# A two-layer transformer on eight cores with the dummy matrix products behind the first transposes taken out

## Chip, cores and metric

The kernel runs on one Trainium2 chip, on all 8 NeuronCores at once, each on its own batch element. The metric is the device time of the slowest core, in microseconds (us). Engines are called by their short names: PE is TensorE, DVE is VectorE, ACT is ScalarE, POOL is GpSimd.

## What is computed

Each core takes one x of 512 tokens by 128 features (four tiles of 128 tokens) and runs four blocks, each of the form "x plus layer norm of block(layer norm of x)". Cut to what matters:

```python
x = x + _layernorm(_L0_attn_ref(_layernorm(x), ...))  # 16 heads of 8, window 128, and a latent branch; a gate mixes both; @ out_w
x = x + _layernorm(_L0_ffn_ref(_layernorm(x), ...))   # relu(x @ Wq1 + b1) @ Wq2 + b2, ternary weights, 512 hidden
x = x + _layernorm(_L1_attn_ref(_layernorm(x), ...))  # 16 heads of 64, causal, rope, rms norm of q and k
x = x + _layernorm(_L1_ffn_ref(_layernorm(x), ...))   # 8 experts of 512, the best 2 of each token weighted
```

All experts are computed for all tokens and weighted afterwards.

## The kernel before

The order of the work on every engine is written out by hand, one instruction stream for each engine, and the streams meet only through semaphores. No scheduler moves anything. Weights that have to be exact to more than bf16 are split into a high and a low bf16 part, so most products come in three passes (high by high, low by high, high by low).

PE's stream (the function under `@block.tensor`) goes through these stages. First come 20 warm-up products and the four transposes of the first norm (`turn_rows(0)`), then layer 0's attention with its windowed scores and its latents. When its values are turned back, the mix of local and remote values is made on DVE (`gate_in`, `gate_out`, last instruction at L1420), PE transposes the mix (L941) and multiplies it by `out_w`. DVE's `add_block` takes the statistics of the result (L1228), normalises, adds to x, and `norm_rows` and `take_means` make the next normalised x (L1248, L1268). PE turns that (`turn_rows`, L732), ACT copies it as bf16, DVE takes the low part (L1273), and the eight products of the first feed-forward layer follow, four for the high and four for the low part. ACT applies relu (L594), DVE splits the result (L1453, L1455), 32 small products make the second layer, and `add_block(5, 1)` with a second `norm_rows` leads to layer 1. There `project` makes q, k and v of a pair of heads, with DVE's first rotation at L1473. After eight pairs the output product of layer 1 ends, DVE and POOL make two more norms (L1228 to L1248 again), PE transposes (L1170), four gate products follow, and then the experts: `up(k)` with six products of 256 columns for each half tile, ACT's gelu and DVE's product behind each, and `down(n)` with twelve products of 128 columns. `up(k)` may run six halves ahead of the DVE product that frees its bank. The router's arithmetic (probabilities, compare, ranks, weights) stands on DVE between its products number 4 to 8.

`keep_clock_up(n, bk, weights, moving)` issues n products of the bf16 identity with columns of the mask table into a PSUM bank that nobody reads before it is written anew (banks 6 and 5 here). These are the dummy products. They show in the trace as `ps<-masks_b,ident_b` with 512 or 256 columns at L721, the line of the helper `mm`. (The attention's own masks use the same tiles, with 128 or 256 columns and, in layer 0, also 512.) `keep_clock_through(norm)` issues 8 dummies, waits for the statistics of one norm (`var_ready`), issues 4, waits for the next, and issues 3. A dummy waits for nothing, but all that stands behind it on PE waits for it.

Of the kernel before, what the change touches and what calls it, by code (L numbers as in the profile page):

```python
# [30 lines left out]
FC = FF // P  # L31
# [44 lines left out]
def build(nc, ins, out):  # L76
    ctx = ExitStack()
    with ctx:
        def sb(name, shape, dt=F32):
            return ctx.enter_context(nc.sbuf_tensor(name, shape, dt))  # L80
# [15 lines left out]
        ident_b = ident_b_t[:, :]  # L96
        masks_b = sb("masks_b", [P, 768], BF16)
# [17 lines left out]
        norm = sb("norm", [P, 3 * T * D])  # L115
# [94 lines left out]
        def bank(i, n=1):  # L210
            return ps[:, i, :] if n == 1 else ps[:, i:i + n, :].rearrange("p b n -> p (b n)")
# [128 lines left out]
        def _(pool):  # L340
            def split_chunk(k):
                kind, _, hi, lo = staged_chunk(k)
                pool.wait_ge(slot_loaded[k % 2], 16 * (k // 2 + 1))
                pool.wait_ge(high_loaded[kind], 16)
                if k == QKV_CHUNKS + DOWN_CHUNKS:
                    pool.wait_ge(b_tr, 2 * PAIRS)
                pool.tensor_tensor(lo, slots[k % 2], hi, ALU.subtract).then_inc(split, 1)
# [371 lines left out]
        def _(pe):  # L719
            def mm(o, l, r, start=True, stop=True):  # L720
                return pe.matmul(o, l, r, start=start, stop=stop, skip_group_check=True)  # L721

            def keep_clock_up(n, bk, weights, moving):

                for _ in range(n):
                    mm(bank(bk)[:, 0:moving.shape[-1]], weights, moving)

            def turn_rows(n):

                for t in range(T):  # L730
                    pe.wait_ge(xn_ready, T * n + t + 1)
                    last = pe.transpose(ps[:, 0, t * P:(t + 1) * P], xn[:, t, :], ident_f)  # L732
                last.then_inc(xnT_ps, 1)

            def bias_rows(bk, w):

                mm(rows_of(bk), onesf[0:1, :], w[0:1, :].unsqueeze(1).to_broadcast([1, T, D]), stop=False)
# [197 lines left out]

            pe.wait_ge(loaded["gate"], all_of["gate"])
            bias_rows(1, c["out_b"])
            keep_clock_up(8, 6, ident_b, masks_b[:, 0:512])
            pe.wait_ge(mix_ready, len(GATE_PARTS))
            for t in range(T):  # L940
                last = pe.transpose(ps[:, 4, t * P:(t + 1) * P], xn[:, t, :], ident_f)  # L941
# [4 lines left out]
            last.then_inc(y_ps, 1)  # L946

            def keep_clock_through(norm):

                for n, k in ((norm, 8), (norm + 1, 4)):
                    keep_clock_up(k, 6, ident_b, masks_b[:, 0:512])
                    pe.wait_ge(var_ready, n + 1)
                keep_clock_up(3, 6, ident_b, masks_b[:, 0:512])

            bias_rows(5, c["b2"])
            keep_clock_through(1)
            turn_rows(1)
            keep_clock_up(3, 6, ident_b, masks_b[:, 0:512])
            pe.wait_ge(quantized, 2)  # L960
            for part, ready, n in ((0, xnT_ready, 2), (1, xl_ready, 1)):
                pe.wait_ge(ready, n)
                for f in range(FC):
                    last = mm(bank(1 + f), ternary_b[:, 0, f * P:(f + 1) * P], xh[:, part, :], start=part == 0,
                              stop=part == 1)
                    if part:
                        last.then_inc(h_ps, 1)
            keep_clock_up(4, 6, ident_b, masks_b[:, 0:512])
            for f in range(FC):
                for part, ready in ((0, h0_hi), (1, h0_lo)):  # L970
                    pe.wait_ge(ready, f + 1)
                    for t in range(T):
                        last = mm(ps[:, 5, t * P:(t + 1) * P], h0[:, part, f, t * P:(t + 1) * P],
                                  ternary_b[:, 1, f * P:(f + 1) * P], start=False, stop=f == FC - 1 and part == 1)
                if f < FC - 1:
                    keep_clock_up(2, 6, ident_b, masks_b[:, 0:256])
            last.then_inc(y_ps, 1)

            keep_clock_through(3)  # L980
            turn_rows(2)
            keep_clock_up(3, 6, ident_b, masks_b[:, 0:512])
            pe.wait_ge(split, QKV_CHUNKS)
            pe.wait_ge(xnT_ready, 3)

# [177 lines left out]
            output(PAIRS - 1).then_inc(y_ps, 1)  # L1163

            keep_clock_up(32, 5, ident_b, masks_b[:, 0:512])
            pe.wait_ge(split, CHUNKS)
            for t in range(T):
                pe.wait_ge(em_ready, t + 1)
                last = pe.transpose(ps[:, 7, t * P:(t + 1) * P], em[:, t, :], ident_f)  # L1170
            last.then_inc(xmT_ps, 1)
            keep_clock_up(5, 5, ident_b, masks_b[:, 0:512])
            pe.wait_ge(xh_hi, 1)
            for t in range(T):
                last = mm(ps[:, 6, t * NE:(t + 1) * NE], xmT[:, t * P:(t + 1) * P], c["gate_w"][:, :])
# [550 lines left out]
```

## Time and profile before

| | us |
|---|---|
| median of 3 timed runs | 303.38 |
| lowest and highest | 303.27, 305.74 |
| profiled execution, span of its slowest core (core 6) | 308.5 |
| spans of its 8 cores | 300.9 to 308.5 |
| PE busy, share of the span | 275.7, 89% |
| DVE busy, share of the span | 204.1, 66% |

The profiled execution has no time of its own beside its spans. A busy PE counts the dummies too. "PEclk" is the clock that the throttle granted to PE, as a share of 2.4 GHz: 1.00 is 2.4 GHz, 0.50 is 1.2 GHz, and 0.81 lies between the two levels. In the timeline views a row gives start, length, engine, line, operation, output and inputs, number of instructions merged, and in brackets the idle time before it with what ended it.

### The profile page before, as it was taken

Reading aid. Unit: us, or ns where it says so; the run is one execution under the profiler, and the core shown is the slowest. Engines: PE = TensorE matmul, PEld = TensorE weight load, DVE = VectorE, ACT = ScalarE, POOL = GpSimd, SP = SyncE. Lnnn points to the kernel's source line nnn. Section 1 sums busy time; section 2 is a strip of 40 time slices with the busy share of each in tenths; the row PEclk is TensorE's granted clock in tenths of the full one; section 3 lists DMA queues with packets and bytes.
Section 4 is the critical chain, followed back from the end, with each engine's and each line's share of the span. In section 5 each row is a group of like instructions: output and inputs, shape, how many; then the busy total and the mean of one; then the engine's idle time right before and its main releaser. Section 6 shows DMA issues by size and latency. Waiting matters only on the chain.

```text
span 308.5 us, 7221 instructions; the slowest of 8 cores (300.9 to 308.5 us)
## 1 busy us (share of the span) xinstructions
PE 275.7 (89%) x2893; PEld 194.8 (63%) x2893; DVE 204.1 (66%) x477; ACT 173.2 (56%) x323; POOL 162.4 (53%) x148
## 2 busy tenths in 40 slices
PE   8799987999999877889999987999799999999980
PEld 3245654757445355656776765776647889999970
DVE  3846376426666857899999999565265965555555
ACT  1465944344223266899788787556106476666640
POOL 2444079960000069999878872576220565555651
PEclk9988888888668876888888898999999999999996
DMA  6999641017000000001102100255000000000001
GB/s 143 246 160 195 199 139 69 2 25 114 0 2 0 0 3 1 2 0 70 55 18 68 39 35 2 82 156 176 0 2 0 4 3 0 2 2 3 0 2 34
DMA packets 7473, 15.84 MB, mean 51 GB/s; under 512 B 2032, under 2 KB 4240, under 8 KB 7184
## 3 DMA queue, kind: packets, MB, share of 16 engines
q1 hardware_dynamic: 6576, 11.08, 12.4%
q0 software_dynamic: 432, 3.93, 7.6%
q8 instruction: 23, 0.38, 0.5%
q10 hardware_dynamic: 432, 0.37, 0.4%
q14 instruction: 10, 0.08, 0.1%
HBM read 19.05 MB, written 0.26 MB: 63 GB/s over the span
## 4 chain that ended last, share of the span: by engine, by line
PE 57%; DVE 20%; ACT 9%; issue 7%; POOL 4%; DMA 1%; POOLq 0%; DVEq 0%; ACTq 0%
PE ps L721 51%; DVE mxw L1497 4%; DVE region L1505 3%; ACT ps L651 2%; DVE bst L1228 1%; PE ps L1017 1%; DMA x<-in_x 1%; POOL region L471 1%; ACT region L650 1%; POOL rstd L352 1%; DVE gu_b L1473 1%; DVE region L1455 1%; DVE mxb L1306 1%; PE ps L873 1%; PE ps L1108 1%
## 5 line engine op out<-in xcount | busy, mean ns | idle before, releaser
L721 PE MATMUL ps<-masks_b,ident_b 128*128 128x128 bf16 (+2 forms) x295 | 62.7, 329 | 3.9 <-DVE mxb L1306 1.7
L721 PE MATMUL ps<-region 128*128 128x256 bf16 (+7 forms) x428 | 59.3, 312 | 5.2 <-DVE mxw L1497 3.9
L471 POOL TENSOR_TENSOR region<-stage,region 128x512 bf16<-128x512 f32 x32 | 37.0, 1162 | 32.0 <-ACT region L706 31.9
L721 PEld LDWEIGHTS ps<-masks_b,ident_b 128*128 128x128 bf16 x295 | 25.3, 105 | 34.3 <-issue 21.8
L721 PE MATMUL ps<-xh,gu_b 128*128 128x256 bf16 x384 | 46.6, 273 | 0.0
L1598 DVE TENSOR_TENSOR stage<-region,ps 128x256 f32<-128x256 f32 x64 | 26.2, 419 | 24.9 <-ACT region L712 24.8
L721 PEld LDWEIGHTS ps<-region 64*128 64x128 bf16 (+3 forms) x428 | 27.5, 104 | 23.4 <-issue 8.7
L721 PEld LDWEIGHTS ps<-xh,gu_b 128*128 128x128 bf16 x384 | 36.4, 98 | 3.7
L712 ACT ACTIVATE region<-ps 128x256 f32<-128x256 f32 x64 | 23.8, 384 | 18.0 <-PE ps L721 17.9
L1306 DVE TENSOR_REDUCE mxb<-ps 128x2 bf16<-128x512 f32 (+1 forms) x28 | 18.2, 686 | 19.9 <-PE ps L721 19.9
L1497 DVE TENSOR_REDUCE mxw<-ps 128x2 bf16<-128x1024 f32 (+3 forms) x32 | 25.6, 824 | 5.8 <-PE ps L721 5.5
L721 PE MATMUL ps<-down_b,region 128*128 128x128 bf16 x384 | 26.5, 219 | 2.0 <-POOL region L471 2.0
L1505 DVE TENSOR_TENSOR region<-ps,region 128x1024 bf16<-128x1024 f32 (+1 forms) x24 | 24.8, 1039 | 4.6 <-ACT ps L651 4.6
L650 ACT ACTIVATE region<-ps 128x1024 bf16<-128x1024 f32 (+1 forms) x24 | 21.2, 884 | 11.8 <-PE ps L721 11.2
L721 PEld LDWEIGHTS ps<-down_b,region 128*128 128x128 bf16 x384 | 23.7, 98 | 3.6 <-POOL region L471 3.1
L434 POOL TENSOR_TENSOR stage<-gu_b,csq 128x256 f32<-128x256 f32 x16 | 11.6, 728 | 26.9 <-ACT gu_b L607 26.9
L721 PE MATMUL ps<-wqkv_b,xh 128*128 128x128 bf16 x288 | 23.4, 243 | 2.0 <-DVE gu_b L1473 1.7
L721 PEld LDWEIGHTS ps<-wqkv_b,xh 128*128 128x128 bf16 x288 | 20.0, 110 | 4.5 <-DVE gu_b L1473 3.7
L706 ACT CAST region<-stage 128x512 bf16<-128x512 f32 x32 | 19.6, 613 | 3.4 <-DVE stage L1598 3.4
L651 ACT ACTIVATE ps<-ps 128x1024 f32<-128x1024 f32 (+1 forms) x24 | 21.2, 882 | 0.0
L447 POOL TENSOR_TENSOR gu_b<-gu_b,rinv 128x512 f32<-128x512 f32 x16 | 16.7, 1044 | 8.1 <-issue 5.9
L442 POOL TENSOR_TENSOR gu_b<-gu_b,stage 128x512 f32<-128x512 f32 x16 | 20.3, 1269 | 0.9
(201 smaller groups left out, 478.9 us busy)
## 6 DMA issues: line engine op xcount, KB each, us to landing
gu_b<-in_gu POOLq DMA_DIRECT2D x1, 2048.0 KB, 23.3
first_w<-in_gu SPq DMA_DIRECT2D x4, 512.0 KB, 3.6
stage<-in_gu SPq DMA_DIRECT2D x4, 512.0 KB, 3.9
stage<-in_wqkv SPq DMA_DIRECT2D x2, 512.0 KB, 14.2
first_w<-in_down SPq DMA_DIRECT2D x2, 512.0 KB, 4.2
stage<-in_down SPq DMA_DIRECT2D x2, 512.0 KB, 3.3
down_b<-in_down POOLq DMA_DIRECT2D x1, 1024.0 KB, 11.6
wqkv_b<-in_wqkv POOLq DMA_DIRECT2D x1, 768.0 KB, 10.8
```

The costliest lines, as they stand in the source:

```text
L442: pool.tensor_tensor(rot1[a], rot1[a], rot2[a], ALU.add).then_inc(b_z, 1)
L447: pool.tensor_tensor(zn[p % 2][a].rearrange("p (k d) -> p k d", d=HD1), rot1[a].rearrange("p (k d) -> p k d", d=HD1), rinv[:, a, :].unsque ...
L471: pool.tensor_tensor(h1[:, n % 4, 1, :], h1f[:, n % 4, :], h1[:, n % 4, 0, :], ALU.subtract)\
L650: act.activation(dst, src, ACT.Exp, scale=SCALE1).then_inc(e1, 1)
L651: act.activation(src, src, ACT.Exp, scale=SCALE1).then_inc(e1, 1)
L706: act.copy(h1[:, n % 4, 0, :], h1f[:, n % 4, :]).then_inc(h1_hi, 1)
L712: act.activation(gact[:, k % RING, :], ps[:, k % RING, 0:256], ACT.Gelu).then_inc(gelu_done, 1)
L721: return pe.matmul(o, l, r, start=start, stop=stop, skip_group_check=True)
L1306: dve.tensor_reduce(mxb[:, g, qb, 2 * half:2 * half + nh], bank(n % 2).rearrange("p (h n) -> p h n", h=nh), X, ALU.max).then_inc(mx0_done, 1)
L1497: last = dve.tensor_reduce(mxw[:, p % 2, qb, :].rearrange("p (h d) -> p h d", h=2)[:, :, 0:1], ps[:, 4:6, col:col + (qb + 1) * P], X, ALU.max)
L1505: dve.tensor_tensor(q[:, 1], ps[:, slot1(i):slot1(i) + 2, 0:(b - a) // 2], q[:, 0], ALU.subtract)\
L1598: dve.tensor_tensor(h1f[:, n % 4, 256 * half:256 * half + 256], gact[:, k % RING, :], ps[:, k % RING, 256:512], ALU.mult).then_inc(h1_read ...
```

## The change

Nine calls of `keep_clock_up`, direct or through `keep_clock_through`, and the function `keep_clock_through` itself are removed. They issue 91 products: 85 with 512 columns and 6 with 256. With `keep_clock_through` two waits of PE on `var_ready` go; the transposes behind them wait for the normalised rows (`xn_ready`) themselves. The 20 warm-up products at the start stay. The streams of DVE, ACT, POOL and SP are unchanged.

```diff
             bias_rows(1, c["out_b"])
-            keep_clock_up(8, 6, ident_b, masks_b[:, 0:512])
             pe.wait_ge(mix_ready, len(GATE_PARTS))
...
-            def keep_clock_through(norm):
-
-                for n, k in ((norm, 8), (norm + 1, 4)):
-                    keep_clock_up(k, 6, ident_b, masks_b[:, 0:512])
-                    pe.wait_ge(var_ready, n + 1)
-                keep_clock_up(3, 6, ident_b, masks_b[:, 0:512])
-
             bias_rows(5, c["b2"])
-            keep_clock_through(1)
             turn_rows(1)
-            keep_clock_up(3, 6, ident_b, masks_b[:, 0:512])
             pe.wait_ge(quantized, 2)
...
-            keep_clock_up(4, 6, ident_b, masks_b[:, 0:512])
             for f in range(FC):
...
-                if f < FC - 1:
-                    keep_clock_up(2, 6, ident_b, masks_b[:, 0:256])
             last.then_inc(y_ps, 1)
...
-            keep_clock_through(3)
             turn_rows(2)
-            keep_clock_up(3, 6, ident_b, masks_b[:, 0:512])
             pe.wait_ge(split, QKV_CHUNKS)
...
-            keep_clock_up(32, 5, ident_b, masks_b[:, 0:512])
             pe.wait_ge(split, CHUNKS)
...
-            keep_clock_up(5, 5, ident_b, masks_b[:, 0:512])
             pe.wait_ge(xh_hi, 1)
```

Around the feed-forward block PE's order before is this; `c_out_w` is the product after the mix, `c_b,onesf` the bias row, L732 the transposes of a norm, `xh,region` the first layer, `region` with 128 columns the second, `wqkv_b,xh` the first projections of layer 1:

```order
L941 MATMUL ps<-c_ident_f,norm 128x128 x4
L721 MATMUL ps<-c_out_w,region 128x128 x4
L721 MATMUL ps<-c_b,onesf 128x512
L721 MATMUL ps<-masks_b,ident_b 128x512 x15
L732 MATMUL ps<-c_ident_f,norm 128x128 x4
L721 MATMUL ps<-masks_b,ident_b 128x512 x3
L721 MATMUL ps<-xh,region 128x512 x8
L721 MATMUL ps<-masks_b,ident_b 128x512 x4
L721 MATMUL ps<-region 128x128 x8
```

In the changed kernel the same place reads, up to layer 1's first projections:

```order
L940 MATMUL ps<-c_ident_f,norm 128x128 x4
L721 MATMUL ps<-c_out_w,region 128x128 x4
L721 MATMUL ps<-c_b,onesf 128x512
L732 MATMUL ps<-c_ident_f,norm 128x128 x4
L721 MATMUL ps<-xh,region 128x512 x8
L721 MATMUL ps<-region 128x128 x32
L732 MATMUL ps<-c_ident_f,norm 128x128 x4
L721 MATMUL ps<-wqkv_b,xh 128x128 x48
```

Nothing has changed its place among the products that do work; only the dummies between them are gone.

Ahead of the experts PE's order before is this; `c_wo` is layer 1's output product, L1170 the transposes, `c_gate_w` the router's product, `xh,gu_b` is `up` and `down_b,region` is `down`:

```order
L721 MATMUL ps<-c_wo,region 128x128 x4
L721 MATMUL ps<-masks_b,ident_b 128x512 x32
L1170 MATMUL ps<-c_ident_f,stage 128x128 x4
L721 MATMUL ps<-masks_b,ident_b 128x512 x5
L721 MATMUL ps<-c_gate_w,norm 128x8 x4
L721 MATMUL ps<-xh,gu_b 128x256 x48
L721 MATMUL ps<-down_b,region 128x128 x12
```

In the changed kernel:

```order
L721 MATMUL ps<-c_wo,region 128x128 x4
L1154 MATMUL ps<-c_ident_f,stage 128x128 x4
L721 MATMUL ps<-c_gate_w,norm 128x8 x4
L721 MATMUL ps<-xh,gu_b 128x256 x48
L721 MATMUL ps<-down_b,region 128x128 x12
```

The 32 dummies that stood in the two norms and the 5 between transposes and gate product are gone; PE has no instruction in that stretch.

## Rows read from the trace of the kernel before

**Rows 1.** The page: span, and the granted clock of the slowest core in 40 slices.
```profile
span 308.5 us, 7221 instructions; the slowest of 8 cores (300.9 to 308.5 us)
...
PEclk9988888888668876888888898999999999999996
```
**Rows 2.** Timeline of PE on core 2, the dummies of `keep_clock_through(1)`.
```profile
85.81 4.26 PE L721 MATMUL ps<-masks_b,ident_b 128*128 128x512 bf16 x15
```
**Rows 3.** Timeline of DVE on core 2, from the mix to layer 1, and its last block.
```profile
81.49 0.29 DVE L1420 TENSOR_TENSOR norm<-region 128x128 f32<-128x128 f32 x1
84.66 0.89 DVE L1228 BATCH_NORM_STATS2 bst<-ps 128x6 f32<-128x128 f32 x4 [2.88 <-PE ps L721]
...
90.78 0.69 DVE L1268 TENSOR_TENSOR x<-x,means 128x512 f32<-128x512 f32 x1
91.88 0.69 DVE L1273 TENSOR_TENSOR xh<-ps,xh 128x512 bf16<-128x512 f32 x1 [0.40 <-ACT xh L483]
...
106.26 0.69 DVE L1273 TENSOR_TENSOR xh<-ps,xh 128x512 bf16<-128x512 f32 x1 [0.41 <-ACT xh L483]
108.70 0.69 DVE L1473 TENSOR_TENSOR gu_b<-ps,csq 128x512 f32<-128x512 f32 x1 [1.75 <-ACT first_w L614]
...
220.71 0.89 DVE L1228 BATCH_NORM_STATS2 bst<-ps 128x6 f32<-128x128 f32 x4 [4.87 <-PE ps L721]
```
**Rows 4.** Timeline of DVE on core 6, the same places in the first norms.
```profile
82.95 0.29 DVE L1420 TENSOR_TENSOR norm<-region 128x128 f32<-128x128 f32 x1
86.67 0.89 DVE L1228 BATCH_NORM_STATS2 bst<-ps 128x6 f32<-128x128 f32 x4 [3.43 <-PE ps L721]
...
92.80 0.69 DVE L1268 TENSOR_TENSOR x<-x,means 128x512 f32<-128x512 f32 x1
94.50 0.69 DVE L1273 TENSOR_TENSOR xh<-ps,xh 128x512 bf16<-128x512 f32 x1 [1.01 <-ACT xh L483]
```
**Rows 5.** Timeline of PE's weight loads on core 6, one dummy at either clock.
```profile
90.79 0.15 PEld L721 LDWEIGHTS ps<-masks_b,ident_b 128*128 128x128 bf16 x1 [0.28 <-issue]
...
92.29 0.11 PEld L721 LDWEIGHTS ps<-masks_b,ident_b 128*128 128x128 bf16 x1 [0.15 <-issue]
```
**Rows 6.** Windows of core 6: stretch, length, busy PE, PEld, DVE, ACT, POOL, PEclk, DMA.
```profile
82.00:84.00 2.00, 2.00 (x8) 0.93 (x7) 1.01 (x4) 0.02 (x1) 0.66 (x2) 0.50 0.00 0
...
240.00:250.00 10.00, 9.16 (x110) 8.04 (x108) 8.60 (x25) 5.34 (x14) 5.60 (x6) 1.00 0.01 2
...
302.00:304.00 2.00, 0.00 (x0) 0.00 (x0) 1.74 (x10) 0.00 (x0) 0.71 (x1) 0.72 0.00 0
```
**Rows 7.** Timeline of DVE on core 5, the entry into layer 1.
```profile
106.92 0.69 DVE L1273 TENSOR_TENSOR xh<-ps,xh 128x512 bf16<-128x512 f32 x1 [0.53 <-ACT xh L483]
110.01 0.69 DVE L1473 TENSOR_TENSOR gu_b<-ps,csq 128x512 f32<-128x512 f32 x1 [2.40 <-ACT first_w L614]
```
**Rows 8.** Windows of core 5, the same stretch.
```profile
106.00:110.00 4.00, 4.00 (x36) 3.13 (x35) 1.08 (x2) 1.79 (x4) 0.48 (x1) 0.58 0.00 0
```
**Rows 9.** Windows of core 0, a stretch in layer 0's attention.
```profile
50.00:58.00 8.00, 6.53 (x51) 4.39 (x52) 3.42 (x7) 3.10 (x5) 7.92 (x6) 0.57 0.00 0
```
**Rows 10.** Timeline of PE on core 6, ahead of and into the experts.
```profile
223.97 7.07 PE L721 MATMUL ps<-masks_b,ident_b 128*128 128x512 bf16 x32
...
233.35 1.06 PE L721 MATMUL ps<-c_gate_w,norm 128*128 128x8 f32 x8
234.26 5.40 PE L721 MATMUL ps<-xh,gu_b 128*128 128x256 bf16 x48
```
**Rows 11.** Groups by form on core 6 in 80.4 to 84.65: busy, mean ns.
```profile
L941 PEld LDWEIGHTS ps<-c_ident_f,norm 128*128 128x128 f32 x4 | 0.8, 218 | 0.5 <-DVE norm L1420 0.4
```
**Rows 12.** The same view in 223.9 to 235.
```profile
L1170 PEld LDWEIGHTS ps<-c_ident_f,stage 128*128 128x128 f32 x4 | 0.6, 138 | 0.9 <-issue 0.6
```
**Rows 13.** Timeline of DVE on core 6 in the experts, product number 4.
```profile
238.57 0.42 DVE L1598 TENSOR_TENSOR stage<-region,ps 128x256 f32<-128x256 f32 x1 [0.30 <-ACT region L712]
```
**Rows 14.** Timeline of DVE on core 0.
```profile
107.57 0.69 DVE L1473 TENSOR_TENSOR gu_b<-ps,csq 128x512 f32<-128x512 f32 x1 [1.71 <-ACT first_w L614]
...
218.18 0.89 DVE L1228 BATCH_NORM_STATS2 bst<-ps 128x6 f32<-128x128 f32 x4 [4.87 <-PE ps L721]
```

## The prediction

> **What bounds the kernel now.** I read the page first, then the timelines of PE and DVE over the places that the change touches, then the granted clock in short windows of several cores, because the cores of this one execution differ in their clock and so price it for me. PE is busy for 89% of the span, but part of that is dummies. The reader should see three things.
>
> First, in the norms the chain runs on DVE, ACT or POOL, and the dummies lie beside it. On core 2, 15 of them take 4.26 us from 85.81 [rows 2], while the transposes behind them need a normalised x that DVE's last instruction before L1268 delivers just before 90.78 [rows 3]. The 32 ahead of the experts take 7.07 us from 223.97 [rows 10]. Without them PE has nothing at all to do there.
>
> Second, the granted clock is not constant. It is 0.81 for most of the first 175 us on core 6, with slices of 0.6 and 0.7 where it fell to half, and 1.00 for nearly all of the rest [rows 1]. When PE has run out of work at the end, the mean of 302 to 304, a stretch with no product in it, is already 0.72, so the clock fell inside it [rows 6]. So it falls a few us after PE stops, and the dummies stand where PE would stop.
>
> Third, half clock doubles a product's time. A dummy of 512 columns comes every 0.15 + 0.28 = 0.43 us at half clock and every 0.11 + 0.15 = 0.26 us at 0.81 [rows 5]; at 1.00 it is 7.07/32 = 0.22 us [rows 10].
>
> **The change, part by part.** The 91 dummies and two waits go. Their own time is worth little where they lie inside a norm. It is worth something where a core is already at half clock and the dummies overrun the norm. Core 6 from L1268 to L1273 takes 94.50 - 92.80 = 1.70 us [rows 4] against 1.10 us on core 2 [rows 3]. What goes against this is the clock. I take it as fallen to half at all three places, and price each term from L1420 to L1473, against a core at 0.81 such as core 2.
>
> - Transposed mix and output product. At 0.81 it takes 84.66 - 81.49 = 3.17 us [rows 3], and on core 6 at half clock [rows 6] 86.67 - 82.95 = 3.72 us [rows 4]. I estimate that 0.27 of the latter is dummies still queued ahead of the transposes. This leaves +0.28.
> - First `turn_rows`. The fp32 weight load of a transpose is 218 ns at half clock [rows 11] and 138 ns at 1.00 [rows 12]. Only what follows the last normalised tile shows. I take +0.13. The bounds are 0 and the +0.60 of core 6, which includes dummies.
> - First layer. DVE's first split waits for five products of 512 columns (four high, one low), then relu. 5 x (0.43 - 0.26) = +0.85, less some waiting that they had for the low part and for three dummies; I take +0.70. The other relus are spaced by ACT and DVE and hide the rest.
> - Second layer. Its products sit behind DVE's splits; only the last four of 128 columns show: 4 x 0.17/4 = +0.17.
> - Second `turn_rows`: +0.13, as above.
> - First projections. Core 5 at a mean of 0.58 [rows 8] takes 110.01 - 106.92 = 3.09 us [rows 7], core 2 takes 108.70 - 106.26 = 2.44 us [rows 3]: +0.65.
>
> The sum is 2.06, and 0.2 more for the next transposes and products of layer 1's entry, which wait in turns on POOL, ACT and DVE: 2.26. The norms between these places do not depend on PE. Against core 6, which already paid for half clock, the first two terms are 3.45 - 3.72 = -0.27 and 1.23 - 1.70 = -0.47, so the sum there is +1.1.
>
> Ahead of the experts the clock is 1.00 and would fall during the 7 us of the two norms. Then:
>
> - the transposes' tail costs +0.1 (218 against 138 ns);
> - the gate product, 1.06 us [rows 10] and bound by fp32 weight loads, costs 1.06 x (218/138 - 1) = +0.6 [rows 11, 12];
> - `up` comes every 5.40/48 = 0.11 us [rows 10] at full clock and, by half of the 0.43 of twice the columns, every 0.21 us at half. How long it stays so is the unknown. Core 5's dip is (0.81 - 0.58)/0.31 x 4 = 3.0 us long [rows 8], core 0's is (1 - 0.57)/0.5 x 8 = 6.9 us [rows 9]. Both are bounds, and I take 5 us behind the first `up`. In 5 us some 23 products pass rather than 44, a loss of 2.4 us.
>
> Not all of that reaches the end: PE has 10 - 9.16 = 0.84 us idle in 240 to 250 [rows 6], which a backlog could swallow. But that idle time comes from the router's work on DVE, which starts behind product number 4. That product starts at 238.57 [rows 13] and would need 30 `up` products first. With 23 of them in 5 us, the other seven in 0.8, and 0.66 for gelu and the way to DVE, it starts at 234.26 + 0.7 + 5.8 + 0.66 = 241.4, later by 2.8. Both ways together give between +2.2 and +3.1; I take +2.8. The bounds are +0.3 (clock back before `up`) and +4 (6.9 us cold).
>
> Together: on the profiled execution's core 6, 308.5 + 1.1 + 2.8 = 312.4. The timed runs have a median of 303.38, which lies 5.1 below this span and within the spans of the less disturbed cores (300.9 to 308.5, [rows 1]). For those the sum is 2.26 + 2.8 = 5.1. Some stretches will still find the clock up on some cores, and the slowest timed core probably has some dip already, so I take +4.3: 307.7.
>
> The Trainium skill, "TensorE: Matmul & The Clock Gate", Part 4, says that transposes do not count as PE activity for the clock. By that rule the transposes that remain would not hold it up, which is what I assume; no row here separates them.
>
> **Rivals.**
>
> A. The clock falls but costs little (about 304.6). It is back before `up` starts, or the feed-forward stretch finds it high; then +0.3 to +0.7 at the experts and about half of 2.06 in the middle, less the dummies that overran: +1.2. For it: the dips in [rows 8] are short. Against it: the last products before `up` are short and leave PE partly idle. The same page of the Trainium skill, Part 1, advises to count a ramp at under 1% of a kernel's span. By that rule the whole would stay under 3.0 us, inside this case; but it speaks of one ramp, and here are three.
>
> B. Not slower, through the other throttle. Cores 2 to 7 run at 0.81 up to about 175 us, cores 0 and 1 do not. From L1473 to the last block's L1228, core 0 needs 218.18 - 107.57 = 110.61 us [rows 14], core 2 220.71 - 108.70 = 112.01 us [rows 3]. If a PE that is quiet from 80 to 108 us let the 0.81 go, 1.4 us would come back, and up to 0.7 ahead of it. It decides if the half-clock terms stay under 2.1 us, that is if the clock does not fall ahead of the experts; the time is then 303.4 - 2.1 = 301.3. 
>
> **How the numbers follow.** The forecast has a chance of 0.50, with a range of its own from 305.8 to 309.8; A 0.27; B 0.08; C 0.15. A measurement of this kernel tells about 1% from no change, here 300.3 to 306.4. Faster by over 1%: half of B, 0.04. Within 1%: A, and the rest of B, 0.30 together. Slower: the forecast and C, 0.66. The range reaches from the middle of A to C.
>
> **What would show it.** In the profile of the changed kernel: PEclk 0.50 at the first layer (some 94), at the first projections (108) and at the first `up` (234) on most cores; L1273 to the first split longer by 0.7; the gate product near 1.7 rather than 1.06; the first 48 `up` products near 8 rather than 5.40 us; product number 4 later by nearly 3 against L1228. The time from L1228 to L1268 in each norm must stay. It is wrong if PEclk is high at the first `up`, if the gate product keeps its 1.06, or if the granted clock of 0.81 ends well before 175 us.

## The result, and the profile after

The changed kernel is slower: the ratio of its times to those of the kernel before is 1.0157, with an interval of 1.0121 to 1.0194, or +3.7 to +5.9 us on 304. Its four runs took 308.50, 309.49, 310.91 and 329.35 us (in this slowest one the cores of one die ran at a lower clock, and the ratio leaves it out); the kernel before took 303.27 to 305.74 beside them. The profiled execution has a slowest core (core 0) of 309.0 us.

The page, in the same two lines as [rows 1]:

```profile
span 309.0 us, 7039 instructions; the slowest of 8 cores (305.7 to 309.0 us)
...
PEclk9999997899756576899999999999956999999995
```

Two things differ. The granted clock falls in slices 11 to 15 and again in slices 30 and 31, where the dummies were. (The dips in slices 7 and 8 and in 16 and 17, at 50 and 118 us, have no dummy of the change near them; the kernel before has such dips too.) And there is no stretch at 0.81, on any core: outside its falls it is at 1.00. PE around the mix and the feed-forward block, core 0:

```profile
81.22 1.11 PE L940 MATMUL ps<-c_ident_f,norm 128*128 128x128 f32 x4 [3.06 <-DVE norm L1403]
83.01 2.08 PE L721 MATMUL ps<-c_out_w,region 128*128 128x128 f32 x8 [0.68 <-ACT region L585]
85.02 2.07 PE L721 MATMUL ps<-c_b,onesf 1*128 1x512 f32 x2
90.50 1.24 PE L732 MATMUL ps<-c_ident_f,norm 128*128 128x128 f32 x4 [3.41 <-DVE norm L1231]
92.51 3.57 PE L721 MATMUL ps<-xh,region 128*128 128x512 bf16 x8 [0.77 <-ACT xh L483]
...
105.77 1.24 PE L732 MATMUL ps<-c_ident_f,norm 128*128 128x128 f32 x4 [5.42 <-DVE norm L1231]
```

The gaps in brackets, 3.06, 3.41 and 5.42 us, are what the dummies filled, and each is followed by products at half clock. DVE on the same core (L1403 is L1420 of before, L1211 is L1228, L1251 is L1268, L1256 is L1273, L1436 is L1453, L1456 is L1473), to be read against [rows 3]:

```profile
80.88 0.29 DVE L1403 TENSOR_TENSOR norm<-region 128x128 f32<-128x128 f32 x1
85.13 0.89 DVE L1211 BATCH_NORM_STATS2 bst<-ps 128x6 f32<-128x128 f32 x4 [3.96 <-PE ps L721]
...
91.25 0.69 DVE L1251 TENSOR_TENSOR x<-x,means 128x512 f32<-128x512 f32 x1
92.47 0.69 DVE L1256 TENSOR_TENSOR xh<-ps,xh 128x512 bf16<-128x512 f32 x1 [0.53 <-ACT xh L483]
95.56 0.43 DVE L1436 CAST region<-region 128x512 bf16<-128x512 f32 x1 [2.40 <-ACT region L594]
...
100.39 0.89 DVE L1211 BATCH_NORM_STATS2 bst<-ps 128x6 f32<-128x128 f32 x4 [0.49 <-PE ps L721]
...
107.73 0.69 DVE L1256 TENSOR_TENSOR xh<-ps,xh 128x512 bf16<-128x512 f32 x1 [0.53 <-ACT xh L483]
110.42 0.69 DVE L1456 TENSOR_TENSOR gu_b<-ps,csq 128x512 f32<-128x512 f32 x1 [2.00 <-ACT first_w L614]
```

From the mix to the first rotation it takes 110.42 - 80.88 = 29.54 us, against 108.70 - 81.49 = 27.21 on core 2 before. All eight cores of the changed kernel take 29.5 to 29.6. Ahead of the experts, PE on core 0, against [rows 10]:

```profile
228.00 1.15 PE L1154 MATMUL ps<-c_ident_f,stage 128*128 128x128 f32 x4 [7.05 <-DVE stage L1231]
230.31 1.88 PE L721 MATMUL ps<-c_gate_w,norm 128*128 128x8 f32 x8 [1.16 <-ACT xh L696]
232.04 8.19 PE L721 MATMUL ps<-xh,gu_b 128*128 128x256 bf16 x48
```

The router's product takes 1.88 us instead of 1.06, the first 48 expert products 8.19 instead of 5.40. DVE's product number 4 (L1581 is L1598 of before) starts 17.74 us behind the first statistics:

```profile
220.98 0.89 DVE L1211 BATCH_NORM_STATS2 bst<-ps 128x6 f32<-128x128 f32 x4 [4.87 <-PE ps L721]
...
238.72 0.42 DVE L1581 TENSOR_TENSOR stage<-region,ps 128x256 f32<-128x256 f32 x1 [0.52 <-ACT region L712]
```

On core 6 before it was 238.57 [rows 13] less 224.17, or 14.40:

```profile
224.17 0.89 DVE L1228 BATCH_NORM_STATS2 bst<-ps 128x6 f32<-128x128 f32 x4 [4.87 <-PE ps L721]
```

Windows of core 0 (columns as in [rows 6]) show the clock falling within the gap and coming back only behind several us of dense products:

```profile
222.00:226.00 4.00, 0.00 (x0) 0.00 (x0) 2.73 (x17) 0.00 (x0) 1.05 (x1) 0.77 0.00 0
226.00:230.00 4.00, 1.15 (x4) 0.73 (x4) 2.15 (x9) 0.81 (x2) 1.01 (x1) 0.50 0.00 0
230.00:238.00 8.00, 7.69 (x38) 5.98 (x39) 2.56 (x7) 3.56 (x8) 0.00 (x0) 0.51 0.00 0
238.00:240.00 2.00, 2.00 (x21) 1.79 (x19) 1.37 (x6) 1.67 (x5) 1.23 (x2) 1.00 0.03 8
```

### The profile page after: what moved, and what is told of

Its sections match the earlier page's. It is cut to its first block, busy times and chain, and to the rows that moved or that the text cites. A ratio compares the mean times of both kernels' runs of the same rounds, so it can differ in the third digit from the quotient of the medians.

```text
span 309.0 us, 7039 instructions; the slowest of 8 cores (305.7 to 309.0 us)
## 1 busy us (share of the span) xinstructions
PE 247.9 (80%) x2802; PEld 182.9 (59%) x2802; DVE 202.9 (66%) x477; ACT 173.3 (56%) x323; POOL 162.2 (52%) x148
## 4 chain that ended last, share of the span: by engine, by line
PE 46%; DVE 22%; issue 13%; ACT 9%; POOL 7%; DMA 1%; POOLq 1%; DVEq 0%; ACTq 0%
PE ps L721 40%; DVE mxw L1480 4%; DVE bst L1211 2%; DVE region L1488 2%; ACT ps L651 2%; POOL wqkv_b L347 2%; DVE ve L1464 1%; DMA x<-in_x 1%; POOL region L471 1%; DVE gu_b L1456 1%; ACT region L650 1%; PE ps L732 1%; DVE x L1245 1%; POOL rstd L352 1%; PE ps L1002 1%
## 5 line engine op out<-in xcount | busy, mean ns | idle before, releaser
L721 PE MATMUL ps<-region 128*128 128x256 bf16 (+7 forms) x428 | 54.7, 294 | 6.1 <-DVE mxw L1480 3.6
L721 PE MATMUL ps<-xh,gu_b 128*128 128x256 bf16 x384 | 49.4, 283 | 0.0
L1581 DVE TENSOR_TENSOR stage<-region,ps 128x256 f32<-128x256 f32 x64 | 26.4, 419 | 27.0 <-ACT region L712 26.9
L721 PEld LDWEIGHTS ps<-xh,gu_b 128*128 128x128 bf16 x384 | 37.9, 102 | 5.1
L721 PEld LDWEIGHTS ps<-region 64*128 64x128 bf16 (+3 forms) x428 | 25.9, 100 | 23.7 <-issue 5.1
L721 PE MATMUL ps<-masks_b,ident_b 128*128 128x128 bf16 (+2 forms) x204 | 34.5, 267 | 2.4 <-DVE mxb L1289 1.5
L721 PE MATMUL ps<-down_b,region 128*128 128x128 bf16 x384 | 26.6, 219 | 2.0 <-POOL region L471 2.0
L721 PEld LDWEIGHTS ps<-down_b,region 128*128 128x128 bf16 x384 | 23.7, 98 | 3.4 <-POOL region L471 2.8
L721 PE MATMUL ps<-wqkv_b,xh 128*128 128x128 bf16 x288 | 22.6, 239 | 3.8 <-DVE gu_b L1456 3.1
L721 PEld LDWEIGHTS ps<-masks_b,ident_b 128*128 128x128 bf16 x204 | 15.0, 100 | 17.0 <-issue 9.8
L721 PEld LDWEIGHTS ps<-wqkv_b,xh 128*128 128x128 bf16 x288 | 19.4, 108 | 5.9 <-DVE gu_b L1456 4.4
```

What stands on the lines that cost most here:

```text
L1581: dve.tensor_tensor(h1f[:, n % 4, 256 * half:256 * half + 256], gact[:, k % RING, :], ps[:, k % RING, 256:512], ALU.mult).then_inc(h1_read ...
```

## Experiments

Each kernel is the one before with only the edit shown or named, except that y5_both, y6_all and y7_norm3 build on one another, as said there. For the core whose last norm starts last in each profile, this table gives in us: when the mix is done, and how long the three stretches behind it take, up to layer 1's first rotation, to the last block's first statistics, and to the last norm's. "Sum" is when that norm starts.

| kernel | mix done | to layer 1 | to last block | to last norm | sum | ratio (interval) |
|---|---|---|---|---|---|---|
| before again (x0_same) | 79.11 | 28.15 | 110.62 | 77.54 | 295.42 | 0.9991 (0.9970 to 1.0011) |
| changed | 80.88 | 29.54 | 110.56 | 81.21 | 302.19 | 1.0157 (1.0121 to 1.0194) |
| x1_no_experts | 79.24 | 28.15 | 110.67 | 81.23 | 299.29 | 1.0125 (1.0106 to 1.0144) |
| x2_no_middle | 81.19 | 29.55 | 110.66 | 77.59 | 298.99 | 1.0103 (1.0078 to 1.0128) |
| x3_no_mix | 81.09 | 28.99 | 110.62 | 77.59 | 298.29 | 1.0079 (1.0064 to 1.0094) |
| x4_no_last5 | 79.90 | 28.14 | 110.63 | 79.14 | 297.81 | one run: 306.50 us |
| x5_only_norm1 | 80.44 | 28.57 | 112.38 | 77.55 | 298.94 | 1.0098 (1.0065 to 1.0131) |
| z1_late | 79.12 | 28.14 | 110.66 | 78.62 | 296.54 | one run: 305.36 us |
| y3_fill_l0 | 77.42 | 28.16 | 110.18 | 77.56 | 293.32 | 0.9950 (0.9925 to 0.9975) |
| y4_fix_mix | 81.18 | 26.56 | 110.64 | 77.61 | 295.99 | 1.0025 (1.0006 to 1.0044) |
| y5_both | 78.84 | 26.54 | 110.66 | 77.59 | 293.63 | 0.9950 (0.9923 to 0.9977) |
| y6_all | 78.81 | 27.35 | 109.39 | 77.58 | 293.13 | 0.9895 (0.9862 to 0.9928) |
| y7_norm3 | 78.08 | 26.55 | 110.50 | 77.57 | 292.70 | 0.9909 (0.9891 to 0.9927) |

**x0_same.** No edit.

> The kernel before once more, unchanged, to see which of its numbers belong to the kernel and which to one execution. Theory (each stretch has its own price, the granted clock of 0.81 is an affair of the execution): time within 0.5% of the kernel before; the stretch from the last mix instruction to layer 1's first rotation takes 26.55 us on a core at 1.00 or 27.2 us at 0.81, the last block's first statistics to the last norm's takes 77.6 us; 0.81 may or may not show. Rival (the dummies of this kernel bring the 0.81 on): all or most cores at 0.81 from about 20 to 175 us again.

No core shows 0.81. Its cores differ in another way. On core 3 the clock falls at 81.6 us, inside the product with `out_w` (L721, `c_out_w`), before the bias row starts at 82.12, and the 15 dummies behind both overrun the norm:

```profile
80.79 1.40 PE L721 MATMUL ps<-c_out_w,region 128*128 128x128 f32 x8 [0.68 <-ACT region L585]
82.12 2.07 PE L721 MATMUL ps<-c_b,onesf 1*128 1x512 f32 x2
84.12 5.50 PE L721 MATMUL ps<-masks_b,ident_b 128*128 128x512 bf16 x15
89.46 0.60 PE L732 MATMUL ps<-c_ident_f,norm 128*128 128x128 f32 x4
```

The window just ahead of the bias row, with the granted clock 0.50:

```profile
81.60:82.10 0.50, 0.50 (x4) 0.29 (x2) 0.00 (x0) 0.44 (x1) 0.00 (x0) 0.50 0.00 0
```

DVE started L1268 at 88.35, so the transposes are late by over 1 us. Six of eight cores take 28.15 us from the mix to layer 1 for this reason; cores 1 and 5, where it does not fall, take 26.55:

```profile
79.81 0.29 DVE L1420 TENSOR_TENSOR norm<-region 128x128 f32<-128x128 f32 x1
106.35 0.69 DVE L1473 TENSOR_TENSOR gu_b<-ps,csq 128x512 f32<-128x512 f32 x1 [1.71 <-ACT first_w L614]
```

That is core 1. Its mix is done late, with a longer stretch at half clock in layer 0, at 50 us, than the others have. It is spared at the mix and reaches layer 1 at 106.35, before core 3 at 107.26; in the changed kernel nobody is spared. The fall at the mix varies from execution to execution: in the five profiles of kernels that are the same up to there (x0_same, x1, x4, x5, z1) it is on 17 of 40 cores, each time inside the `out_w` product. Of the 17 cores with the longer stretch in layer 0, 15 are spared, of the other 23 only 8. But the core that ends last has the fall in four of the five.

**x1_no_experts.** Only the last 37 dummies go.

```diff
-            keep_clock_up(32, 5, ident_b, masks_b[:, 0:512])
-            keep_clock_up(5, 5, ident_b, masks_b[:, 0:512])
```

> Only the 32 and the 5 dummies ahead of the experts are gone. Theory: the last block's first statistics to the last norm's take 81.2 us as in the changed kernel (77.6 before), gate stretch 1.87 us, all ahead of it as in the kernel before; time +3.6 us, ratio 1.012. Rival (the loss comes mostly from the middle, and the experts' ring takes up the slow start): +1 us or less, ratio under 1.004.

As the theory had it: the experts' stretch takes 81.23 us on the core that ends last (79.65 to 81.23 over the eight), 3.7 more than before, and the ratio is 1.0125.

**x2_no_middle.** All other removals of the change, the 37 stay.

> All dummies around the mix, the feed-forward block and its two norms are gone, the 37 ahead of the experts stay. Theory: mix to layer 1's first rotation takes 29.55 us (26.55 before at 1.00, 27.2 at 0.81), the experts' stretch 77.6 us as before; time +2.5 us, between +1.0 (slowest core before already disturbed there) and +3.0, ratio 1.003 to 1.010; with x1 the two add up to the whole change. Rival on the other throttle: no core shows 0.81 in this kernel, many do in the unchanged one, and up to 1.4 us of the loss comes back between layer 1's entry and the last block, so the ratio is under 1.003.

The stretch takes 29.55 us on all cores, but the time rose by 3.1 us, just above the range. A likely reason is the one seen in x0_same: the core that was late already (mix done at 81.19) now pays 29.55, where most such cores paid 26.55 before. The rival on the 0.81 falls: neither this kernel nor x0_same shows it. x1 and x2 add up to +6.9 us, as do the sums of the table (302.19 - 295.42 = 6.8); the timed change is +4.8, at most +5.9. So on the slowest core the two halves do not add up. On the mean of all eight cores they nearly do: that mean is 300.9 us in the 13 timed runs of the kernel before beside x1 and x2, 303.5 in x1, 303.2 in x2, and 306.3 in the three runs of the changed kernel that its ratio counts, or +2.6, +2.3 and +5.4. Which core ends last changes from run to run, so the costs on the slowest core need not add.

**x3_no_mix.** Only the 8 dummies ahead of the transposed mix go.

```diff
-            keep_clock_up(8, 6, ident_b, masks_b[:, 0:512])
```

> Only the 8 dummies ahead of the transposed mix are gone. Theory (each gap of PE is paid for behind it, until dense products bring the clock back): the stretch from the mix to the first statistics takes 4.25 us as in the changed kernel (2.88 before at 1.00, 3.17 at 0.81), the 15 dummies behind it then bring the clock back, so the first layer's stretch stays at 2.04 to 2.28 us; in all +1.1 to +1.4 us, ratio 1.004. Rival (the bias row and products before it are enough to hold the clock over 3 us): no change, ratio 1.000.

4.25 us as expected, but the 15 dummies behind it, now always begun at half clock, overrun the norm on every core: L1268 to L1273 takes 1.6 to 2.5 us rather than 1.07. So the ratio is 1.0079, twice what I expected. In the stretch that they guard, these 8 dummies are worth 4.25 - 2.88 = 1.37 of the middle's 3.0 us; taken out alone they cost three quarters of what the whole middle costs (0.79% of 1.03%), because of that overrun.

**x4_no_last5.** Only the 5 dummies between the last transposes and the router's product go.

```diff
-            keep_clock_up(5, 5, ident_b, masks_b[:, 0:512])
```

> Only the five dummies between the last transposes and the router's product are gone, the 32 ahead of them stay. Theory (the clock falls some us after PE goes quiet, and a gap of 1.3 us is too short): granted clock 1.00 through 220 to 250 us, router's product and first experts as before, 77.6 us from the last block's first statistics to the last norm's. Rival (what precedes the router's product is what holds the clock): half clock within the first 48 expert products and more than 79 us.

The theory fell, the rival held. PE of core 2 (x31, as one record of the 32 dummies is missing):

```profile
214.66 6.85 PE L721 MATMUL ps<-masks_b,ident_b 128*128 128x512 bf16 x31
221.66 1.01 PE L1170 MATMUL ps<-c_ident_f,stage 128*128 128x128 f32 x4
223.82 1.60 PE L721 MATMUL ps<-c_gate_w,norm 128*128 128x8 f32 x8 [1.16 <-ACT xh L696]
225.28 8.17 PE L721 MATMUL ps<-xh,gu_b 128*128 128x256 bf16 x48
```

With one gap of 1.16 us between fp32 work, and 32 dummies ahead of it, the clock fell on all eight cores, in the router's product or right behind it, and the stretch takes 79.1 (six cores) or 80.8 us (two cores). It is not the length of a gap alone that counts: in x0_same a gap of 1.90 us between dummies, which ends at 101.47 on core 0, is followed by no fall in the next 8 us on any core (though in y6_all below it is, on five cores). Around the gap of x4 stand fp32 transposes and fp32 products of 8 columns; which of them matters is not shown. The Trainium skill, "TensorE: Matmul & The Clock Gate", Part 4, says that work in transpose mode does not count as PE-busy in the same way. The run agrees in direction, but does not separate transposes from the gap and the narrow products around it.

**x5_only_norm1.** Only `keep_clock_through(1)` and the 3 dummies behind its transposes go.

> Only keep_clock_through(1) and the three dummies behind its transposes are gone (18 products around the first feed-forward norm); the 8 ahead of the mix and all later ones stay. Theory (where a core already falls to half clock around 82 us, the 15 dummies overrun the norm by 1.0 to 1.6 us, which is about what a slow first layer costs): on such cores the transposes' stretch goes from 2.1 to 2.7 us down to 1.22 and the first layer's from 2.04 to 3.09, together 28.15 us from the mix to layer 1 as before or up to 0.2 more; on the others 26.55 becomes 27.8. Time of the slowest core: ratio 1.000 to 1.003. Rival (the dummies earn their place on every core): ratio 1.005 or more.

The two stretches came out, 1.22 and 3.09 us, and the two cores that had fallen at the mix take 28.4 us in all. But the other six take 28.6 rather than 27.8, and the ratio is 1.0098, as the rival had it. On these six the clock falls once more at layer 1's entry (3.09 us from L1273 to L1473, against 2.40), and on four of them a longer fall from 116 us costs 1.7 us up to the last block (112.38 instead of 110.62). The later falls thus sit elsewhere than in x0_same; that the one moved the other is likely, not shown.

**z1_late.** Ten dummies instead of 37, around the transposes.

```diff
-            keep_clock_up(32, 5, ident_b, masks_b[:, 0:512])
+            pe.wait_ge(var_ready, 7)
+            keep_clock_up(5, 5, ident_b, masks_b[:, 0:512])
```

> The kernel before with the 32 dummies ahead of the last transposes replaced by 5 that wait for the second norm's statistics; the 5 behind the transposes stay. PE is idle for some 5.5 us, then has 10 dummies of 512 columns around the transposes. Theory (the clock has fallen by then, and what counts is how early dense products start again): half clock at the transposes; the clock is back sooner than without any dummies, so from the last block's first statistics to the last norm's 78.5 to 80.5 us (77.6 with all dummies, 81.2 with none). Rival (a few dummies right ahead of the work are enough): 77.6 us.

78.3 to 78.6 us: 10 dummies keep 2.6 of the 3.7 us, although the clock has fallen before them. Core 3, with the 48 products at 5.40 us:

```profile
223.37 2.32 PE L721 MATMUL ps<-masks_b,ident_b 128*128 128x512 bf16 x5 [5.48 <-DVE ve L1235]
...
228.26 0.95 PE L721 MATMUL ps<-c_gate_w,norm 128*128 128x8 f32 x8
229.07 5.40 PE L721 MATMUL ps<-xh,gu_b 128*128 128x256 bf16 x48
```

**y3_fill_l0.** Dummies where there were none.

```diff
                     g = TURN0_AT[h]
+                    if g == 0:
+                        keep_clock_up(14, 1, ident_b, masks_b[:, 0:512])
                     pe.wait_ge(oT_ready, g + 1)
```

> The kernel before with 14 dummies of 512 columns added in layer 0's attention, where PE waits 3.9 to 4.3 us for ACT before the first values are turned. Theory (every gap of PE of this length costs the same way): no half clock between 46 and 57 us, the mix is done 1.6 to 3.4 us earlier on most cores, time -1.5 to -2.5 us, ratio 0.992 to 0.995. Rival (behind this gap ACT and DVE bound, not PE): ratio 1.000.

Faster, ratio 0.9950. The clock stays up from 46 to 58 us (in x0_same seven of eight cores fell there) and the latest mix is done at 77.42. Core 0:

```profile
46.00:58.00 12.00, 11.29 (x122) 7.20 (x120) 5.30 (x10) 5.55 (x8) 11.75 (x9) 1.00 0.15 45
```

**y4_fix_mix.** Around the mix, with the second bias row moved behind eight dummies.

```diff
-            keep_clock_up(8, 6, ident_b, masks_b[:, 0:512])
+            keep_clock_up(13, 6, ident_b, masks_b[:, 0:512])
...
+            keep_clock_up(3, 6, ident_b, masks_b[:, 0:512])
             pe.wait_ge(mixT_ready, 1)
...
+            keep_clock_up(8, 6, ident_b, masks_b[:, 0:512])
             bias_rows(5, c["b2"])
-            keep_clock_through(1)
+            pe.wait_ge(var_ready, 2)
+            keep_clock_up(4, 6, ident_b, masks_b[:, 0:512])
+            pe.wait_ge(var_ready, 3)
+            keep_clock_up(3, 6, ident_b, masks_b[:, 0:512])
```

> The kernel before with 13 dummies rather than 8 ahead of the transposed mix, 3 more while ACT copies it, and the bias row moved behind the next 8, so that the PE stretch around the fp32 products has no gap. Theory (six of eight cores fell to half clock at 80 to 82 us in the unchanged kernel's second profile, and then the dummies overran the norm): no half clock at 80 to 86, mix to layer 1's first rotation 26.5 us on all cores instead of 28.15, time -1.6 us, ratio 0.995. Rival (the fp32 and bias products, with one row of weights, are what lets the clock fall, gap or not): the fall stays, the longer row of dummies overruns by the same or more, ratio 1.000 to 1.003.

The fall at the mix is gone on all cores and the stretch is 26.5 to 27.4 us, yet the time did not go down by 1.6 us; it rose by 0.25%, with an interval just clear of no change. Core 5 ends last:

```profile
81.18 0.29 DVE L1425 TENSOR_TENSOR norm<-region 128x128 f32<-128x128 f32 x1
107.74 0.69 DVE L1478 TENSOR_TENSOR gu_b<-ps,csq 128x512 f32<-128x512 f32 x1 [1.71 <-ACT first_w L614]
```

It was late from layer 0, and such cores mostly did not have the fall at the mix. That alone does not explain the miss: the mean of all eight cores did not go down either (301.0 us in 12 timed runs, 300.7 in 22 of the kernel before). On four cores of this profile the clock falls instead at 100 to 103 us, around the end of the second norm, and costs 0.5 to 0.8 us at layer 1's entry. Where the rest went stays open.

**y5_both** joins the edits of y3_fill_l0 and y4_fix_mix.

> The kernel before with both additions: 14 dummies in layer 0's gap and the gapless PE stretch around the mix. Theory: no half clock from 46 to 57 and from 80 to 86 us on any core; mix done at 75 to 77.5 us, 26.5 to 27.4 us from there to layer 1's first rotation; the slowest core gains 1.5 us from each, ratio 0.990 to 0.993. Rival (as the second addition alone did not show in the time, what is gained there is lost at layer 1's entry, where the fall then comes earlier): ratio 0.995 as with the first alone.

0.9950, as with the first alone, not the 0.990 to 0.993 of the theory. Its last core had lost its time before 15 us, in layer 0's start. The rival named the right number; the loss it put at layer 1's entry is on one core of eight.

**y6_all** is y5_both with dummies at layer 1's entry (and one more in layer 0).

```diff
                 for p in turn:
+                    if p == 0:
+                        keep_clock_up(7, 3, ident_b, masks_b[:, 0:512])
                     turn_part(p, 0)
```

and the same ahead of `turn_part(p, 1)`.

> As y5_both, 15 dummies in the layer 0 gap, and 7 dummies into a free bank ahead of each of the first two transposed q and k tiles of layer 1, where PE waits 1.8 us for POOL and the clock fell in every profile so far. Theory: no half clock between 100 and 125 us; from layer 1's first rotation to the last block's first statistics 109.4 us rather than 110.2 to 112.4; ratio 0.985 to 0.990. Rival (that stretch waits on DVE and POOL, its clock costs nothing, or the dummies overrun POOL): as y5_both or 0.3 to 1 us slower than it.

Ratio 0.9895, faster than both kernels. The windows of core 4:

```profile
98.00:104.00 6.00, 4.00 (x18) 1.88 (x17) 4.76 (x19) 2.17 (x3) 0.00 (x0) 0.78 0.00 0
104.00:130.00 26.00, 20.68 (x243) 14.38 (x241) 20.77 (x31) 20.07 (x42) 23.38 (x26) 0.99 0.01 2
```

The fall of 115 to 122 us is gone on all cores but one (core 5), four cores take 109.4 us to the last block. A fall at 98 to 102 us is left on five cores.

**y7_norm3** is y6_all with one more edit.

```diff
-                for n, k in ((norm, 8), (norm + 1, 4)):
+                for n, k in ((norm, 8), (norm + 1, 11)):
```

> As y6_all, with 11 dummies rather than 4 in the second norm ahead of layer 1, where PE was idle for 1.9 us; in y6_all's profile the clock fell behind it, at 98 to 102 us, on five of eight cores, and those took 27.1 to 27.4 us instead of 26.55 from the mix to layer 1's first rotation. Theory: no fall there, 26.55 us on all cores, the slowest core gains up to 0.8 us, ratio 0.986 to 0.989. Rival (the gap is not what makes it fall, or 12 dummies in a row overrun the norm): 27.1 us and more on some cores again, ratio 0.989 to 0.992.

The stretch is 26.55 us on all eight cores, as expected, but the ratio is 0.9909, outside the theory's 0.986 to 0.989 and not told apart from y6_all. The core that ends last still falls to half clock at 116 us and takes 110.50 us to the last block, where six of the others take 109.4.

## Why the prediction was right, and where its steps were off

Direction and cause came out as forecast, by half clock behind each gap, with the norms between unchanged (6.12 us each, before and after). The size did too, +4.3 us said and +3.7 to +5.9 measured, but in part by luck, as the steps show. Against a core at 0.81, as the prediction reckoned:

- Transposed mix and output product: +0.28 said, 4.25 - 3.17 = +1.08 measured. This is the most mis-sized term of the middle. I took core 6 as the price of half clock, but only its transposes ran at half; its fp32 products did not. At half they take 2.08 us.
- Both `turn_rows`: +0.13 each said, +0.12 each measured (1.22 against 1.10).
- First layer: +0.70 said, 3.09 - 2.27 = +0.82.
- Second layer: +0.17 said, 4.83 - 4.88 = -0.05. On core 0 the clock is back at 1.00 from 98 us, and the last four products, which alone were to show, come at 99.95.
- First projections: +0.65 said, 2.69 - 2.44 = +0.25. They do run at half clock, all the way: on core 0 the granted clock is 0.50 from 106 to 110.5 us. What was too dear is the price from core 5. There three dummies, at half clock as well, stood ahead of the projections, which began 0.35 us behind L1273 (106.92 [rows 7]); in the changed kernel they begin with it, at 107.73. Core 5 before, then core 0 of the changed kernel with one of its windows:

```profile
105.99 1.49 PE L721 MATMUL ps<-masks_b,ident_b 128*128 128x512 bf16 x3
107.27 3.20 PE L721 MATMUL ps<-wqkv_b,xh 128*128 128x128 bf16 x36
...
107.73 4.45 PE L721 MATMUL ps<-wqkv_b,xh 128*128 128x128 bf16 x45 [0.72 <-issue]
109.00:110.50 1.50, 1.50 (x17) 1.50 (x16) 0.08 (x1) 1.10 (x3) 0.56 (x1) 0.50 0.00 0
```

- Layer 1's entry: +0.2 said, nothing measured (110.56 against 110.1 to 110.7 on the cores of x0_same).
- Experts: +2.8 said, 81.2 - 77.55 = +3.7 measured. Transposes +0.15 (said +0.1), the router's product +0.8 (said +0.6). From there to the router's first step it is 6.83 - 4.46 = +2.4, and the router itself takes 0.3 longer. I had guessed 5 us of half clock behind the first `up`; on core 0 it lasts until about 238, nearly 6 us. Product number 4 is later by 17.74 - 14.40 = 3.3 us, where I had 2.8.

The middle's errors offset one another: its terms add up to 2.34 measured against 2.26 said, with the mix too small by 0.8 and the first layer by 0.1, the second layer, the first projections and layer 1's entry too large by 0.8 together. The base itself was an accident, as the 0.81 came in one profile only: from the mix to layer 1 the changed kernel takes 29.55 us, and before it was 26.55 on a core without a fall and 28.15 on one with it, so the middle costs 3.0 or 1.4 us. The experts came out too small by 0.9 us. Alone the two parts cost 3.1 and 3.8 us of time, together 4.8; that my deduction of 0.8 from the sum of 5.1 brought it near the measured time rests on no row. Two slips of counting changed nothing: the chances within 1% and above add up to 0.31 and 0.65, not 0.30 and 0.66, and PE loses four waits on `var_ready`, two in each of two calls.

Of the rivals, A (the clock is back before `up`) falls with the 8.19 us of the first 48 products. C did not come. B's time did not come, and its mechanism could not be seen: the 0.81 of the first profile is in none of the later ones, with or without dummies, so it goes with single executions. One of the signs of being wrong that I had named thus came up, as the 0.81 did not end before 175 us but never began; whether a quiet PE would have ended it stays open. By the limiter rule of the Trainium skill ("TensorE: Matmul & The Clock Gate", Part 1) it comes with dense products on three cores of a die; x0_same has the same dense products on all cores, and its clock is 1.00 from 20 to 48 us on every one. The advice of the Trainium skill (same page and Part) to count a ramp at under 1% of the span does not carry this kernel: x1 alone, one ramp, costs 1.25%. The smaller one in x3, with 0.79%, agrees with it.

What the prediction left out is that the dummies of the kernel before fail often, on 17 of 40 cores in the five profiles named above. Their overrun was priced from core 6, but taken as one core's accident. On a core that has it, it hides 1.6 of the 3.0 us that the middle costs.

## What to carry to other kernels

Price a stretch that keeps PE's clock up by what stands behind it: the products at half clock until dense ones have brought it back, fp32 products included. Look for falls in the granted clock on every core before adding or removing such work, since a fall costs nothing while another core ends later, and all of it on the core that ends last. Dummies also have to fit their gap at half clock, or they delay what they were to help.

## What the runs showed of the hardware that was not expected

- One gap of 1.16 us among fp32 transposes and 8-column products, behind 32 dummies of 512 columns, was followed by half clock on all eight cores (x4_no_last5), while a longer gap of 1.90 us between dummies, in the second norm ahead of layer 1, was followed by it on no core in x0_same and on five of eight in y6_all.
- With the dummies in, the clock falls at the mix inside the fp32 `out_w` product, behind gaps of 1.22 and 0.68 us around the fp32 transposes, on 17 of 40 cores and on each of them before the bias row starts (core 3 of x0_same: 81.6 and 82.12 us), so the bias row does not set it off. With both gaps filled and the row moved it did not fall (y4_fix_mix).
- The granted clock of 0.81 was there on six cores in one profile of the kernel before and in none of the 13 profiles taken since. From layer 1's first rotation to the last block it cost 112.0 - 110.6 = 1.4 us. What sets it off was not found.
